# Routing stage of a two-stage kernel (graph attention, then eight experts): the order of VectorE's work, merged small operations, and what runs between the stages

### What does this kernel compute?

```python
x = x + _L0_gnn_ref(_layernorm(x), adj, W, a)
    # Wh = h @ W; e = leaky_relu(s1[:, None] + s2[None, :]); masked by adj; softmax(e) @ Wh
x = x + _L0_ffn_ref(_layernorm(x), Wr, br, ln_g, ln_b, W1, b1, W2, b2)
    # logits = xt @ Wr + br; probs = softmax(logits); top 2, weights = top_p / sum
    # xn = (xt - mu) * rsqrt(var + eps); xe = xn * ln_g[e] + ln_b[e]
    # y[e] = gelu(xe @ W1[e] + b1[e]) @ W2[e] + b2[e]; out = sum of weights * y of the two experts
```

### What does the change do?

- The moments are no longer aggregated by `bn_aggr`: mean and variance of both layernorms are computed from the halves that `bn_stats` leaves, for all eight graphs at once, in `dve_roots`.
- `dve_roots` no longer alternates with `dve_choose`: it runs first, with the moments; `dve_choose` then runs with `dve_norm2` (and the low halves of the weights). Roots, means, shifts are double-buffered.
- `dve_place` runs one iteration later, alternating with the residual and the second moments; one more iteration at the end. The running count per expert is added to the base of each region instead of being a separate sum and matmul operand; the two shares of a row come from one `exp` of +gap and -gap and one reciprocal; token ids are written by GpSimd.
- TensorE does the attention product of oct `i` at the end of iteration `i` instead of at the start of `i+1`, and both fronts before the logits. ScalarE does `act_gap` after the two norms.
- The split of one expert's weights is done in each of eight loop iterations (ScalarE from `i` = 5, VectorE from `i` = 6), the bias products too, instead of at the end.
- The last scatter is issued in the routing stage. The zero rows of the second pass are written during the first tiles of the expert stage.

```diff
+        def zero_tail(sp, l, e):
+            rows, width = ((firsts_dram, R1), (seconds_dram, R2))[l]
+            base = (e - l) * CAP
+            row = sp.value_load(tails[0:1, l, e:e + 1], min_val=base, max_val=base + TOKENS)
+            sp.dma_start(rows[bass.ds(row, TILE), :].rearrange("(c p) r -> p c r", p=P),
+                         zeros[:, :, 0:width]).then_inc(tails_zero[l], 16)
...
                 nc.tensor.matmul(rank_m, tri[:], hot[:], start=True, stop=False)
-                for s in range(1, OCT):
-                    nc.tensor.matmul(rank_m[:, s * 2 * E:], ones[:], hot[:, 0:OCT - s], start=False, stop=False)
-                nc.tensor.matmul(rank_m.rearrange("p (b l) -> p b l", l=2 * E), ones[:],
-                                 taken[:].rearrange("p l e -> p (l e)").unsqueeze(1).to_broadcast([P, OCT, 2 * E]),
-                                 start=False, stop=True).then_inc(rank_ps, 1)
+                for s in range(1, OCT + 1):
+                    last = nc.tensor.matmul(rank_m[:, s * 2 * E:], ones[:], hot[:, 0:OCT + 1 - s], start=False,
+                                            stop=(s == OCT))
...
+            def pool_ids(pool, j):
+                if j >= NS:
+                    pool.wait_ge(scattered[j % NS], 16 * OCT * (j // NS))
+                nc.gpsimd.iota(stage[j % NS][:, :, ID:ID + 1].bitcast(I32), pattern=[[N, OCT], [1, 1]], base=j * OCT * N,
+                               channel_multiplier=1).then_inc(id_ok, 1)
...
             def dve_moments1(dve, j, r):
-                chain = Chain(dve, moment1_step)
                 dve.wait_ge(tok_in[j % TOKR], 16 * (j // TOKR + 1))
                 for b in range(OCT):
-                    chain.mark(nc.vector.bn_stats(bn[:, b, :], tok_of(j, b)))
+                    ins = nc.vector.bn_stats(bn[r][:, 0, b, :], tok_of(j, b))
+                    if b == OCT - 1:
+                        ins.then_inc(moment1_step, 1)
                     yield True
-                for b in range(OCT):
-                    dve.wait_ge(moment1_step, b + 1)
-                    last = nc.vector.bn_aggr(mv[r][:, b, :], bn[:, b, :])
-                    if b < OCT - 1:
-                        yield True
-                chain.mark(last)
+            def dve_roots(dve, one, two, r):
+                chain = Chain(dve, root_step)
+                n = slice(0 if one is not None else 1, 2 if two is not None else 1)
+                m = slice(n.start, 3 if two is not None else 1)
+                if one is not None:
+                    dve.wait_ge(moment1_step, one + 1)
+                if two is not None:
+                    dve.wait_ge(moment2_step, 1)
+                even, odd = bn[r][:, n, :, 1], bn[r][:, n, :, 4]
+                chain.mark(nc.vector.tensor_tensor(apart[:, n, :], even, odd, ALU.subtract))
+                yield True
+                nc.vector.tensor_tensor(mean[r][:, n, :], even, odd, ALU.add)
+                yield True
+                chain.mark(nc.vector.tensor_tensor(within2[:, n, :], bn[r][:, n, :, 2], bn[r][:, n, :, 5], ALU.add))
                 yield True
                 chain.follow()
-            def dve_roots(dve, one, r_one, two):
-                chain = Chain(dve, root_step)
-                if one is not None:
-                    chain.mark(nc.vector.tensor_scalar(var[:, 0, :], mv[r_one][:, :, 1], EPS, None, ALU.add))
+                chain.mark(nc.vector.scalar_tensor_tensor(apart[:, n, :], apart[:, n, :], 0.25, apart[:, n, :],
+                                                          ALU.mult, ALU.mult))
+                yield True
+                chain.follow()
+                chain.mark(nc.vector.scalar_tensor_tensor(vari[:, n, :], within2[:, n, :], 1.0 / D, apart[:, n, :],
+                                                          ALU.mult, ALU.add))
+                yield True
+                chain.follow()
+                if two is not None:
+                    nc.vector.tensor_scalar(var[:, 2, :], vari[:, 1, :], 1.0 + EPS, EPS * EPS, ALU.mult, ALU.add)
                     yield True
-                if two is not None:
-                    dve.wait_ge(moment2_step, OCT + 1)
-                    chain.mark(nc.vector.tensor_scalar(var[:, 1, :], mv2[:, :, 1], EPS, None, ALU.add))
+                chain.mark(nc.vector.tensor_scalar(var[:, n, :], vari[:, n, :], EPS, None, ALU.add))
+                yield True
+                chain.follow()
+                if one is not None and one >= 2:
+                    dve.wait_ge(xn_ok, 2 * one - 2)
+                if two is not None and two >= 2:
+                    dve.wait_ge(xh2_ok, two - 1)
+                chain.mark(nc.vector.tensor_scalar(seed[:, m, :].bitcast(I32), var[:, m, :].bitcast(I32),
+                                                   -0.5, ROOT_SEED, ALU.mult, ALU.add))
+                yield True
...
                 if one is not None:
-                    if one >= 1:
-                        dve.wait_ge(xn_ok, 2 * one)
-                    nc.vector.tensor_copy(root1[:], src[:, 0, :]).then_inc(root1_ok, 1)
-                    yield True
-                    nc.vector.scalar_tensor_tensor(shift1[:], mv[r_one][:, :, 0], -1.0, src[:, 0, :],
+                    if one >= 2:
+                        dve.wait_ge(xn_ok, 2 * one - 2)
+                    nc.vector.scalar_tensor_tensor(shift[r][:, 0, :], mean[r][:, 0, :], -0.5, root[r][:, 0, :],
                                                    ALU.mult, ALU.mult).then_inc(root1_ok, 1)
                     yield True
                 if two is not None:
-                    if two >= 1:
-                        dve.wait_ge(xh2_ok, two)
-                    nc.vector.tensor_copy(root2[:], src[:, 2, HALF:]).then_inc(root2_ok, 1)
-                    yield True
-                    nc.vector.scalar_tensor_tensor(shift2[:], mv2[:, HALF:, 0], -1.0, src[:, 2, HALF:],
+                    if two >= 2:
+                        dve.wait_ge(xh2_ok, two - 1)
+                    nc.vector.scalar_tensor_tensor(shift[r][:, 1, :], mean[r][:, 1, :], -0.5, root[r][:, 2, :],
                                                    ALU.mult, ALU.mult).then_inc(root2_ok, 1)
                     yield True
-                    if two >= 1:
-                        dve.wait_ge(lg_read, two)
+                    chain.mark(nc.vector.tensor_tensor(tiny[:, 0, :], var[:, 2, :], root[r][:, 2, :], ALU.mult))
+                    yield True
+                    if two >= 2:
+                        dve.wait_ge(lg_read, two - 1)
                     chain.follow()
-                    chain.mark(nc.vector.tensor_tensor(ratio[:], tiny[:, 0, :], src[:, 1, :], ALU.mult))
+                    chain.mark(nc.vector.tensor_tensor(ratio[two % 2][:], tiny[:, 0, :], root[r][:, 1, :], ALU.mult))
                     yield True
                     chain.follow()
-            def dve_norm2(dve, j):
...
+                chain.mark(nc.vector.tensor_tensor(lower[:], picks[:, 0, :], picks[:, 1, :], ALU.is_gt))
+                yield True
+                chain.mark(nc.vector.tensor_tensor(gap[:], best[:, 1, :], best[:, 0, :], ALU.subtract))
                 yield True
                 chain.follow()
                 if j >= 1:
                     dve.wait_ge(rank_ps, j)
-                nc.vector.tensor_tensor(hot[:], ends2[:].rearrange("p l b -> p b l").unsqueeze(3).to_broadcast([P, OCT, 2, E]),
+                nc.vector.tensor_tensor(hot[:, 0:OCT], ends2[:].rearrange("p l b -> p b l").unsqueeze(3).to_broadcast([P, OCT, 2, E]),
                                         ranked[:].unsqueeze(1).unsqueeze(1).to_broadcast([P, OCT, 2, E]),
                                         ALU.is_equal).then_inc(both_ok, 1)
+                yield True
+                chain.mark(nc.vector.tensor_scalar(sign[:], lower[:], 2.0, -1.0, ALU.mult, ALU.add))
+                yield True
+                chain.follow()
+                if j >= 1:
+                    dve.wait_ge(egap_ok, j)
+                nc.vector.tensor_tensor(gap[:], gap[:], sign[:], ALU.mult).then_inc(gap_ok, 1)
                 yield True
             def dve_place(dve, j):
                 r = j % NS
                 chain = Chain(dve, place_step)
-                nc.vector.tensor_copy(stage[r][:, :, ID].bitcast(I32), ids[:, j * OCT:(j + 1) * OCT])
-                yield True
-                nc.vector.tensor_tensor(lower[:, 0, :], picks[:, 0, :], picks[:, 1, :], ALU.is_gt)
-                yield True
-                chain.mark(nc.vector.tensor_tensor(lower[:, 1, :], picks[:, 0, :], picks[:, 1, :], ALU.is_lt))
-                yield True
                 dve.wait_ge(egap_ok, j + 1)
                 chain.mark(nc.vector.tensor_scalar(share[:], egap[:], 1.0, None, ALU.add))
                 yield True
                 chain.follow()
-                chain.mark(nc.vector.reciprocal(first[:], share[:]))
-                yield True
-                chain.follow()
```

(169 more changed lines are left out.)

146 lines of the change are left out of this document (58 added, 88 removed).

### What did one profiled run look like?

One profiled execution on the slowest core, in us unless ns is written; L12 is line 12 of the kernel. 1 busy time (PEld: TensorE's weight loads), 2 busy tenths in 40 slices (PEclk: granted clock), 3 DMA queues, 4 the chain that ended last, 5 costly groups with the idle time before them and its releaser, 6 DMA issues.

```text
span 874.8 us, 19477 instructions
## 1 busy us (share of the span) xinstructions
PE 723.1 (83%) x4114; PEld 601.6 (69%) x4114; DVE 704.4 (81%) x2835; ACT 576.5 (66%) x1220; POOL 435.2 (50%) x447
## 2 busy tenths in 40 slices
PE   2887877787785460799999999999999999999990
PEld 1666766676675460588888888877888888888870
DVE  5689999999999890488888888877788878878870
ACT  2677767766775220577777777777777777777760
POOL 0004543453454613055655656666666657666663
PEclk9999999999997555799999999999999999999995
DMA  8612232421121286455674776788666556455320
GB/s 209 201 38 74 98 123 74 135 75 61 51 82 66 80 265 215 126 161 178 224 232 163 229 253 187 252 273 285 216 221 207 173 165 218 130 183 154 113 70 17
DMA packets 98785, 137.29 MB, mean 157 GB/s; under 512 B 11349, under 2 KB 79503, under 8 KB 98720
## 3 DMA queue, kind: packets, MB, share of 16 engines
q1 hardware_dynamic: 78944, 93.60, 34.6%
q0 software_dynamic: 18304, 42.39, 13.7%
q10 hardware_dynamic: 1472, 0.60, 0.3%
HBM read 53.19 MB, written 55.57 MB: 124 GB/s over the span
## 4 chain that ended last, share of the span: by engine, by line
PE 44%; issue 4%; SPq 4%; DMA 3%; POOL 3%; DVE 3%; ACT 1%; ACTq 0%; POOLq 0%; DVEq 0%
PE ps_l L1123 19%; PE ps_l L1135 18%; PE ps_x L1112 3%; PE ps_y L1144 3%; POOL out L1210 1%; SPq L1240 1%; DMA xs<-first_rows 1%; DVE hs L1192 1%; DMA second_rows<-xs 1%; SPq L1239 1%; POOL first_rows L111 1%; SPq L106 1%; DVE xs L1202 1%; DVE hs L1184 1%; DMA xs<-second_rows 1%
## 5 line engine op out<-in xcount | busy, mean ns | idle before, releaser
L1123 PE MATMUL ps_l<-xT,w1c 128*128 128x512 f32 x912 | 244.3, 403 | 2.1 <-DVE xT L1177 1.5
L111 POOL DMA_INDIRECT first_rows<-stage x128 | 126.3, 987 | 218.9 <-DVE stage L772 155.7
L1135 PE MATMUL ps_l<-hs,w2c 128*128 128x512 f32 x912 | 229.3, 400 | 0.0
L1192 DVE TENSOR_TENSOR hs<-hf,hs 128x512 fp32r<-128x512 f32 x304 | 211.0, 700 | 10.3 <-ACT hs L1164 2.2
L1216 POOL DMA_INDIRECT second_rows<-xs x152 | 152.7, 1005 | 121.2 <-DVE xs L1202 84.3
L1157 ACT ACTIVATE hf<-ps_l,bias 128x512 f32<-128x512 f32 x304 | 195.1, 689 | 21.8 <-DVE hs L1192 10.5
L1210 POOL DMA_INDIRECT out<-xs x152 | 154.2, 1015 | 87.8 <-DVE xs L1202 48.9
L1123 PEld LDWEIGHTS ps_l<-xT,w1c 128*128 128x128 f32 x912 | 166.9, 190 | 36.1 <-issue 2.9
L1135 PEld LDWEIGHTS ps_l<-hs,w2c 128*128 128x128 f32 x912 | 166.0, 189 | 32.6
L1184 DVE CAST hs<-hf 128x512 fp32r<-128x512 f32 x152 | 78.6, 517 | 76.7 <-ACT hf L1157 74.2
L1170 ACT ACTIVATE yT<-ps_l,bias 128x512 f32<-128x512 f32 x76 | 52.4, 690 | 99.9 <-PE ps_l L1135 99.9
(11 more groups left out here) (157 smaller groups left out, 999.2 us busy)
## 6 DMA issues: line engine op xcount, KB each, us to landing
xs<-first_rows SPq DMA_DIRECT2D x38, 520.0 KB, 4.0
xs<-second_rows SPq DMA_DIRECT2D x38, 516.0 KB, 3.9
w1c<-w1s SPq DMA_DIRECT2D x31, 512.0 KB
w2c<-w2s SPq DMA_DIRECT2D x31, 512.0 KB, 3.0
tok<-in_x SPq DMA_DIRECT2D x15, 512.0 KB, 5.0
first_rows<-zeros SPq DMA_DIRECT2D x8, 520.0 KB, 4.3
second_rows<-zeros SPq DMA_DIRECT2D x8, 516.0 KB, 5.7
second_rows<-xs POOLq DMA_INDIRECT x152
```

The lines of the kernel that those rows point to most:

```text
L111: nc.gpsimd.indirect_dma_start(out=firsts_dram, out_offset=bass.IndirectOffsetOnAxis(ap=stage[r][:, b, SLOT1:SLOT1 + 1].bitcast(I32), axis=0),
L1123: last = nc.tensor.matmul(ps_l1[c][:], w1c[r][:, a, c * P:(c + 1) * P], xT[r][:, b, :], start=(n == 0), stop=(n == 2))
L1135: last = nc.tensor.matmul(ps_l2[:], w2c[r][:, a, c * D:(c + 1) * D], hs[r][:, b, c, :], start=(c == 0 and n == 0), stop=(c == HC - 1 and n ...
L1192: nc.vector.tensor_tensor(hs[q % 2][:, 1, c, :], hf[c][:], hs[q % 2][:, 0, c, :].bitcast(F32), ALU.subtract).then_inc(low_ok, 1)
```

### How long did it take before?

| | before |
|---|---|
| time, median of 3 runs | 880.68 us (878.29 to 880.78) |
| the profiled execution, its time / its span | 876.57 / 874.8 us |
| busy share of the span: PE, DVE, ACT, POOL | 83%, 81%, 66%, 50% |
| 60 to 180 us (routing): busy PE, DVE, ACT, POOL, of 120 us | 91.57, 116.62, 84.25, 53.70; granted PE clock 0.99 |
| 420 to 600 us (experts): busy PE, DVE, of 180 us | 178.53, 148.59; granted PE clock 1.00 |
| 330 to 350 us: busy PE, DVE, of 20 us | 0, 0 |
| L588 and L599 (bn_aggr): start to start of one | 0.08, 0.09 us |
| small operations in `alternate`, start to start: roots; choice | 0.07 to 0.09; 0.13 us |
| the same alone in a chain: choice (303.49 to 303.74 us) | 0.26 us |

### What did the forecast say?

The prediction took VectorE to bound the routing loop and TensorE the expert stage. It summed +5 and +8 us in the loop and -25 us behind it (-12, -9, -4) to -12 us, about 868 us, range 853 to 880.

### Faster or slower?

Run time went up by 0.68%.

| | before | after |
|---|---|---|
| median time, 20 runs each | 880.33 us (876.38 to 885.56) | 886.17 us (880.83 to 891.08) |
| ratio, 95% interval | | 1.0068 [1.0048, 1.0087] |
| span of the profiled execution | 874.8 us | 882.5 us |
| 60 to 180 us: VectorE busy / granted PE clock | 116.62 / 0.99 | 109.48 / 0.84 |

The changed kernel is 0.68% slower. Forecast were 868 us and 80% for faster.

The account below looks back on a forecast made before the run.

Parts of the forecast that it names:

- the price of the loop: Routing loop: about +5 us for the new order plus about +8 us for the sixteen low halves, +13 us.
- VectorE sets the pace of the loop, the other engines do not: Routing stage: VectorE is busy 97% of 60 to 180 us at nearly full clock, and the other engines are not.
- Less interleaving costs more than the removed operations save, +0.3 us per iteration, +5 us: Routing loop: roots and choice standing alone, at 0.20 to 0.26 us a step, make 14.2 us instead of 13.5; about +5 us.
- 0.3 us of waiting for the logits: Routing loop: this wait was subtracted from +0.6 us, leaving +0.3 us per iteration.
- The sixteen low halves cost about 8 us in the loop: Routing loop: sixteen low halves of the weights enter at 0.64 us each, about +8 us after overlap.
- The low halves before the last choice and the count go, -4 us: End of the routing stage: four low halves before the last choice, and the count, go; -4 us.
- The gap, -21 us: Between the stages: last eight scatters go under plan and zero rows, -12 us; half the zero rows leave the queue, -9 us.
- Zero rows beside a stage that TensorE bounds are free: Expert stage: zero rows written later, beside a stage bound by TensorE, cost nothing.
- The strongest rival: Routing loop: dearer chained operations, 1.5 us longer per iteration, +24 us with the +8, against -25: about 888 us; slower had 0.11.

### Why was the prediction wrong?

The forecast had +13 us in the routing loop, -25 us behind it and nothing in the expert stage, -12 in all. The traces show +21.1, -19.3 and +7.8 us, and -1.9 in the start: +7.7. Two steps failed above all: the price of the loop, and the step that called zero rows beside a stage bound by TensorE free.

The main cause of the measured 0.68% is VectorE's loop: its thirteen steady iterations grew from 215.3 to 236.3 us, +21.1, and ate all that was won from the plan to the first tile of the expert stage (-18.9 us). The growth has two parts, and a run separates them. With the whole split of the experts' weights put back behind the loop, these iterations take 225.1 us and the kernel 878.24 us (0.9993 of before, interval 0.9976 to 1.001; the change itself 1.0068): 11.2 us of the 21.1 are the weights, of which 3.8 are saved later. So without the split in the loop the change is level with the kernel before; the split, +7.4 us net by the traces, makes it slower. The other 9.9 us are the reordered work. The kernel before with nothing but roots and choice separated takes 908.29 us (1.034), +2.1 us per iteration; of this 0.76 us per iteration remain in the changed kernel without the split. That the merged operations and the hidden placement give back the other 1.4 is a difference between two runs, not a measurement of either. The second loss is in the expert stage, +7.8 us.

Point by point:

- *VectorE sets the pace of the loop, the other engines do not.* Right for the kernel before, and nearly for the changed one: in the thirteen iterations it waited for TensorE's logits twice, 1.1 us in all, before, and three times, 2.6 us, after. But the statement had no number for how near the others were. With roots and choice in turn again in the changed kernel, iterations without weights took 21.4 to 22.8 us and not the 15.4 that VectorE's work alone would take (an estimate from its steps), and the kernel 934.09 us; with TensorE's logits ahead of its second front (the first products of the next group of graphs, in two halves) as well, 897.12 us. A ring of waits stood close behind: VectorE reads the logits and computes the roots, ScalarE makes the norms from them, TensorE computes its fronts and the next logits. The forecast never asked what it was for that the roots come ahead of the read, and this is it: with the changed order of TensorE, the separation that costs 2.1 us per iteration in the kernel before saves 3.8 (286.0 against 236.3 us for the thirteen).
- *Less interleaving costs more than the removed operations save, +0.3 us per iteration, +5 us.* The mechanism and its sign were right, also that chained small operations take 0.20 to 0.26 us. The size was off: 17.5 instead of 16.8 us, +9.9 us over thirteen iterations. The sum of VectorE's work from the residual to the end of the iteration, 14.2 us, was met, but by errors that cancel: residual, second moments and placement took 4.45 us for 4.7, first moments and roots 5.2 for 4.8 (the Newton steps follow at 0.22, not 0.20 us), the choice 4.6 for 4.7. Against the 13.5 us of before that is +0.7, which the forecast wrote as +0.6, and then it subtracted 0.3 us of waiting for the logits. This term failed: the trace before shows such a wait in two of the thirteen iterations, 1.1 us in all, so there was nothing to subtract. The same separated chains also run behind the loop, where the forecast had no price for them (see below).
- *The sixteen low halves cost about 8 us in the loop.* Named too narrowly: the split as a whole costs 11.2 us there, of which 2.6 are waits for the logits that the loop without the split does not have; the other 8.6 are near the 8. With VectorE's half of the split alone taken out, the loop gained 2.5 us only, since ScalarE's 1.3 us and TensorE's bias products then made VectorE wait up to 2.4 us at a time, 10.1 us in all. Work added to three engines in one iteration is not priced by one of them.
- *The low halves before the last choice and the count go, -4 us.* From iteration 16 to the first value of the plan only 0.4 us were won, but not because this term was wrong: with the split put back there and behind the plan, 3.1 us and 0.7 us more are needed, 3.8 together. Most of it, 2.3 us, is from four low halves that stood ahead of the roots of iteration 16; four more had run in a wait for the last logits, and taking their 2.5 us out of it brought 0.7. What the forecast left out is that the separated chains run in this stretch too: without the split it takes 27.9 us against 25.2 before, +2.7, and in the kernel before with roots and choice separated 28.1.
- *The gap, -21 us.* From the first value of the plan to the first transpose of the expert stage it was nearly right, -18.9 us, again by parts that cancel: with the zero rows of the second pass back in the gap it is 11.3 us longer, where the forecast had 9, so that about 7.6 are left for the last eight scatters and w1's low halves (0.7), where it had 12 for the scatters. The scatters run beside the plan, and from 340 to 350 us the DMA engines are busy 98% of the time; the part of the scatters was not measured alone.
- *Zero rows beside a stage that TensorE bounds are free.* Wrong, and with 7.8 us a large part of the 20 us between forecast and traces. With the zero rows back in the routing stage the expert stage took 520.6 us, as before the change (520.9), instead of 528.7. The step that failed is that "TensorE-bound" was read from 420 to 600 us; in the first tiles the buffers are not yet ahead. Two blocks of 516 KB went into SyncE's queue in front of the rows of the sixth tile, which were in use only 7.6 us after their issue, where the median load lands after 4.2; TensorE stood for 4.2 us and came back at half clock. The sixth tile and the one before it took 18.9 us instead of 12.9, 6 of the 7.8 us. It remains the better place, since in the gap the same zeros take 11.3 us.

The sum of the forecast, 5 + 8 - 25 = -12 us, against +9.9 + 11.2 - 0.4 - 18.9 + 7.8 = +9.6 us, and -1.9 us in the start, which varies by almost 4 us (67.4 to 71.2) between runs that leave it as it is in the changed kernel: +7.7 us between the two profiles, +5.8 between the medians.

The strongest rival, a loop 1.5 us longer per iteration by dearer chains and 888 us in all, named the right place with twice the size (0.76 us), and had nothing for the expert stage. That its 888 us lie near the measured 886.17 is luck.

That TensorE's granted clock in the loop is lower after the change (0.84 against 0.99 in 60 to 180 us) explains little of the time: with the weights out of the loop it is 0.90 and VectorE never waits for the logits in the thirteen iterations, and an iteration still takes 17.6 us; with only the zero rows put back it was 0.90 too and the loop took 235.6 us, as long as with 0.84. It counts where the ring binds, as in the runs that interleave again. Why it fell was not tried.

### What carries over to other kernels?

In a loop that one engine fills, price a new order by start-to-start times of its operations, once in turn with others and once alone in a chain, and count the links that lose their partner; here that difference was worth 2.1 us of 16.8. Then follow the ring through the other engines as well, because the second limit can be about 1 us behind and decides whether a part of a change may be undone by itself. Before moving transfers under a stage that is bound by compute, look at its first tiles, where nothing has been loaded ahead, and not at its steady part.

### What did the runs show of the hardware?

- Dependent small VectorE operations with a semaphore between them follow at 0.22 us (128x24) and 0.26 us (128x64); where chains alternate, an operation of these shapes adds 0.07 to 0.09 and 0.13 us. The Trainium skill, page "VectorE: DVE Perf Modes", section "The DRAIN you can't avoid", says that a semaphore after each of eight copies cost nothing over one at the end, and its rules for kernel authors advise to minimize the count of operations and not of semaphores. The page does not say whether its copies depend on each other, and no run here changes the number of semaphores alone. What these runs add is the order: with the same operations and the same semaphores, the choice took 3.6 us alone in a chain, and choice, moments and roots together 7.9 us instead of 5.75. By the count of operations alone the separation in the kernel before would have cost nothing; it cost 30 us.
- VectorE's waits for its own results are not named in the traces: its busy time in 60 to 180 us fell from 116.62 to 109.48 us while its named waits stayed nearly the same (4.0 and 4.4 us) and it went on setting the pace.
- The same eight front matmuls took 1.05 us at TensorE's full level (2.4 GHz) and up to 1.9 us at its half level. In the changed kernel with roots and choice in turn again they took 1.91 us at 240.27 us, after waits of 1.25, 0.89 and 2.31 us for ScalarE, and in the expert stage of the changed kernel six matmuls took 2.91 us instead of 1.6 after a wait of 4.2 us. That lengthens a ring that passes through it. A wait is not always ahead of the fall, nor a fall always behind a wait: in the changed kernel the level fell at 96.9 and 114.0 us while TensorE worked on the logits, and in the kernel before it stayed at the full level after a wait of 2.64 us at 115.91 us.
